# Tables of the last layer cleared bit by bit from SBUF, second layer's rows through PSUM, and the last layer's masks and source comparison moved

## The chip, the core and the metric
The kernel runs on one core of one Trainium2 chip, in fp32. The metric is the device time of one execution in microseconds: 21310.87 us, median of three runs (21305.66 to 21319.04).

## The reference
A graph network of four layers on 12500 nodes (32 features) and 400000 edges, sorted by target `dst`. Each layer gathers features of `src`, makes a message per edge, sums messages by `dst`, and ends in a layer norm with the residual.

```python
# layer 0: per-edge weights from an MLP on edge_attr_32, products with x[src] and edge_attr_4, summed by dst
# layer 1: x[src] times nine edge coefficients (1 + 3 + 5), mixed by W, summed by dst
# layer 2: attention: softmax over each dst's edges, weighted sum of x[src]
# layer 3: relu(relu([x[dst], x[src], edge_attr_16] @ W1f + b1f) @ W2f + b2f) summed by dst ("forward"),
#          the same with the roles of src and dst exchanged, summed by src ("backward"), then a node MLP
x = layernorm(x + aggregate)      # after each layer
```

In layer 3 the backward messages are summed by `src`, which isn't sorted. That sum is what the tables `flows` are for.

## The kernel before, in words
Edges go in G = 625 groups of E = 640, as T = 5 tiles of 128 edges on the partitions. The targets of a group lie in a window of W = 64 nodes, so a sum by `dst` is five matmuls with a one-hot mask (128 edges x 64 nodes), added by VectorE to the node array `S` (L1393). Four rings of buffers (`RING` = 4) stand between loads and work: SP loads indices and edge attributes, POOL gathers node rows with one indirect DMA per tile (L613 in layers 0 to 2). Each engine runs its own program in the order in which it is written, with semaphores between them; a loop body (`groups`) handles four groups. The four layers run one after the other; between two of them the sums are folded, normalized and written as the next table of rows (`fold_nodes`, `between`).

Layer 0. TensorE: `hidden0` (L719), `weights0` (L732), `agg0` (L744). ScalarE: two relus (L1122, L1123), `scale0` (L1135) and the mask `onehot0` by squares and a relu (L1144, L1148). VectorE: the products (from L1435) and sums. At the head of its program, ahead of all that, ScalarE issues 14 DMAs that write zeros to the two tables `flows` (12928 rows of 352 floats each, 36.4 MB together) from a row of zeros in HBM (L1116). SP waits for them only ahead of layer 3 (`flows_zero`).

Layer 1. VectorE makes the mask (`narrow_onehot`, L1383) and three products of the gathered rows `xs` with edge coefficients `sh`, all in SBUF, into `prod` (L1567, L1568, L1571; `prod` stands in the tile `arena`). TensorE sums them over the mask (`agg1`, ten matmuls, L835), ScalarE copies the result out (`out1`, L1215 and L1216), TensorE mixes (`mix1`, L841 and L842), VectorE adds to `S`.

Layer 2 isn't touched, except that it shares `one_hot` with a default argument that leaves it as it is.

Layer 3. Per group POOL issues ten indirect DMAs: five gather the source's features together with its accumulated part from a table (L630), for the group three ahead, and five write the part with the new messages back (L647, `scatter`). Two edges of one tile with the same source mustn't write different sums: `same` (128 x 128 per tile, L1827) marks equal sources, TensorE sums the messages over it (`combine`, L1025), and a reduction of `same` times the lower triangle `tri` (L1833) sends all edges but one to a dump row. VectorE also makes the target mask (L1820), the forward mask (L1383), and adds the combined messages to the gathered part (`add_held`, L1849). TensorE runs `pre` (L978), `srcT` (L964), `second` (L1002, L1004), `fwd_agg` (L1012) and `combine` (L1025); ScalarE `relu3` (L1304), `srcT` (L1298) and `relu_out` (L1311).

```python
                for k in range(T):
                    source(ahead, theirs[k], first)
                    if k == 0:
                        ready(turn)
                    scatter(turn, mine[k])
```

Of the kernel before, what the change touches and what calls it, by code (L numbers as in the profile page):

```python
# [24 lines left out]
P = 128  # L25
T = 5
# [35 lines left out]
def graph_kernel(nc, a, out):  # L62
# [9 lines left out]
    ZEROS = [(lo, min(NB, NT // P + 1 - lo)) for lo in range(0, NT // P + 1, NB)]  # L72
# [4 lines left out]
    with ctx:  # L77
# [99 lines left out]
        back_tmp = sb("back_tmp", [P, 3, T])  # L177
        msg3 = sb("msg3", [P, T, 64])
# [59 lines left out]
        eps = sb("eps", [P, 1])  # L238
        unit = sb("unit", [P, 1])
# [32 lines left out]
        agg_out, mix_mm = counter("agg_out"), counter("mix_mm")  # L272
        waits_passed = sem("waits_passed")
# [9 lines left out]
        index_ready, retired = sem("index_ready"), counter("retired")  # L283
# [4 lines left out]
        row_copied, logit_ready = counter("row_copied"), counter("logit_ready")  # L288
        xt_mm, xt_low, xt_high = counter("xt_mm"), counter("xt_low"), counter("xt_high")
# [97 lines left out]
        def sp_program(sp, wide):  # L387
# [87 lines left out]
            sp.wait_ge(flows_zero, 16 * len(flows) * len(ZEROS))  # L475
# [230 lines left out]
        def pe_program(pe, wide):  # L706
# [121 lines left out]

            def agg1(turn, s, slot, oh):
# [14 lines left out]
            if not wide:  # L844
                agg1(Turn(0, 0, G), 0, 0, 0)
# [4 lines left out]
                groups(pe, 1, G, body)  # L850
                mix1(G - 1)
            else:
                def body(turn):
                    def window(s, node):
# [172 lines left out]

            t0 = Turn(0, 0, G)
# [82 lines left out]
        def act_program(act, wide):  # L1111
            act.preload_act_table(ACT.Sqrt)
            for table in flows:
                view = table.rearrange("(p n) f -> p n f", p=P)
                for lo, n in ZEROS:
                    act.dma_start(view[:, lo:lo + n, :], a["c_zero"].to_broadcast([P, n, ROW])).then_inc(flows_zero, 16)  # L1116
# [23 lines left out]
            def onehot0(turn, first=False):  # L1140
# [5 lines left out]
                if not first:  # L1146
                    act.wait_ge(agg_mm[0], past(turn.g - 1))
                act.activation(onehot[:, turn.c % 2, :, :], apart[:, :, :], ACT.Relu, bias=unit[:, :], scale=-1.0)\  # L1148
                   .then_inc(onehot_ready[0], 1)
# [3 lines left out]
            else:  # L1153
                def body(turn, first=False):
                    relu0(turn)
                    scale0(turn, first)
                    onehot0(turn, first)
# [3 lines left out]
                groups(act, 2, G, body)  # L1161
# [56 lines left out]
            def body(turn):  # L1218
                if not wide:
                    out1(turn.g)  # L1220
                else:
                    windows(act, turn, lambda s, node: out1(s))
            groups(act, 0, G, body)
# [88 lines left out]

            act.wait_ge(stack_zero, 2)
            srcT(Turn(0, 0, G))

            def body(turn):
                relu3(turn)
                srcT(turn.near(1))
                relu_out(turn)
            groups(act, 0, G - 1, body)  # L1320
# [57 lines left out]
        def dve_program(v, wide):  # L1378
# [3 lines left out]
            def one_hot(slot, r):  # L1382
                return v.tensor_tensor(onehot[:, slot, :, :], iota[:, :].unsqueeze(1).to_broadcast([P, T, W]),  # L1383
# [74 lines left out]

            def narrow_onehot(layer, turn, first=False):

                if not first:
                    v.wait_ge(agg_mm[layer], past(turn.g - 1))
                one_hot(turn.c % 2, rel_of(turn)).then_inc(onehot_ready[layer], 1)
# [93 lines left out]
            def products1(turn, first=False):  # L1557
                slot, lap, local = turn.ring(1)
                v.wait_ge(gathered[slot], lap * (16 * T) + 16 * T)
# [5 lines left out]
                x = xs[:, slot, 0:T * 32].rearrange("p (t f) -> p t f", t=T)  # L1565
# [12 lines left out]
            if not wide:  # L1578
                narrow_onehot(1, Turn(0, 0, G), True)
                products1(Turn(0, 0, G), True)  # L1580

                def body(turn):
                    narrow_onehot(1, turn)
# [239 lines left out]
            def same_source(turn):  # L1823
# [322 lines left out]
```

## Time and profile before

| | us |
|---|---|
| median of three runs | 21310.87 |
| the profiled execution, own time | 21230.33 |
| its span, first to last instruction | 21228.4 |
| layer 0: starts of POOL's first and last gather | 95.7 to 4697.1 |
| layer 1: starts of ScalarE's first and last copy L1215 | 4763.6 to 8761.2 |
| layer 3: starts of POOL's first gather and last scatter | 12855.7 to 21007.6 |

The profile is read by stretches, because the four layers have different limits. For a stretch it gives the busy time of each engine and the count of its instructions. POOL's indirect DMAs are the same kind of work in all layers, 15625 in all, so a layer's pace can be read as its length divided by their number. "Idle before" is the time in which an engine had nothing running ahead of an instruction, with what ended it; "issue" means that it waited for nothing that the profile shows.

### The profile page before, as it was taken

Reading aid. Unit: us, or ns where it says so; the run is one execution under the profiler, and the core shown is the slowest. Engines: PE = TensorE matmul, PEld = TensorE weight load, DVE = VectorE, ACT = ScalarE, POOL = GpSimd, SP = SyncE. Lnnn points to the kernel's source line nnn. Section 1 sums busy time; section 2 is a strip of 40 time slices with the busy share of each in tenths; the row PEclk is TensorE's granted clock in tenths of the full one; section 3 lists DMA queues with packets and bytes.
Section 4 is the critical chain, followed back from the end, with each engine's and each line's share of the span. In section 5 each row is a group of like instructions: output and inputs, shape, how many; then the busy total and the mean of one; then the engine's idle time right before and its main releaser. Section 6 shows DMA issues by size and latency. Waiting matters only on the chain.

```text
span 21228.4 us, 320077 instructions
## 1 busy us (share of the span) xinstructions
PE 16566.3 (78%) x71454; PEld 12804.8 (60%) x71454; DVE 10118.2 (48%) x33501; ACT 5075.3 (24%) x13921; POOL 15277.9 (72%) x15653
## 2 busy tenths in 40 slices
PE   0999999997777777766666667777877778778775
PEld 0677777767777777655555554555555555555553
DVE  0788888883333333466666663333333333333333
ACT  0566666650000000122222221111111111111111
POOL 0677777767777777777777776777777777777774
PEclk9999999995555555566556555555555555555555
DMA  8211111111111111122222223222222222222223
GB/s 73 33 27 27 27 27 27 27 27 17 17 17 17 17 17 17 28 41 41 41 41 41 41 41 80 75 75 75 75 75 75 75 75 74 75 75 74 75 75 113
DMA packets 1787660, 1045.44 MB, mean 49 GB/s; under 512 B 1161951, under 2 KB 1566656, under 8 KB 1787458
## 3 DMA queue, kind: packets, MB, share of 16 engines
q1 hardware_dynamic: 1241538, 593.18, 10.9%
q0 software_dynamic: 520000, 415.40, 10.4%
q10 hardware_dynamic: 26080, 36.41, 2.3%
q8 instruction: 14, 0.23, 0.0%
q14 instruction: 28, 0.23, 0.0%
HBM read 977.30 MB, written 102.47 MB: 51 GB/s over the span
## 4 chain that ended last, share of the span: by engine, by line
PE 37%; POOL 28%; issue 16%; DMA 13%; ACTq 2%; DVEq 1%; DVE 1%; ACT 1%; POOLq 0%; SPq 0%
POOL xs L613 18%; PE ps L732 13%; DMA arena<-flows,idx 7%; POOL flows L647 6%; DMA xs<-rows,idx 5%; PE ps L1004 5%; POOL arena L630 4%; PE ps L874 4%; PE ps L744 4%; PE ps L1002 3%; PE ps L964 3%; PE ps L719 2%; ACTq L1116 2%; PE ps L1025 1%; PE ps L1012 1%
## 5 line engine op out<-in xcount | busy, mean ns | idle before, releaser
L613 POOL DMA_INDIRECT xs<-rows,idx x6250 | 6035.1, 966 | 1935.9 <-issue 1879.0
L613 POOL DMA_INDIRECT xs<-in_x,idx x3125 | 2949.8, 944 | 1736.7 <-issue 1247.2
L630 POOL DMA_INDIRECT arena<-flows,idx x3125 | 3131.4, 1002 | 987.4 <-issue 892.2
L647 POOL DMA_INDIRECT flows<-arena,back_idx x3125 | 3104.1, 993 | 966.2 <-issue 949.4
L835 PE MATMUL ps<-onehot,arena 128*128 128x64 f32 (+1 forms) x12500 | 2747.0, 417 | 579.0 <-DVE arena L1571 579.0
L835 PEld LDWEIGHTS ps<-onehot,arena 128*128 128x128 f32 (+1 forms) x12500 | 2630.0, 324 | 729.1 <-DVE arena L1571 716.6
L732 PE MATMUL ps<-w,arena 65*128 65x256 f32 x6250 | 2896.8, 650 | 0.0
L732 PEld LDWEIGHTS ps<-w,arena 65*128 65x128 f32 x6250 | 1997.8, 332 | 654.3 <-DVE arena L1439 202.1
L1393 DVE TENSOR_TENSOR S<-ps,S 32x64 f32 (+1 forms) x1875 | 390.1, 208 | 3576.7 <-PE ps L1012 3569.6
L874 PE MATMUL ps<-ident,xs 128*64 128x128 f32 x6250 | 1401.6, 405 | 666.2 <-DMA xs<-rows,idx 664.4
L964 PE MATMUL ps<-ident,arena 128*32 128x128 f32 x3125 | 768.6, 411 | 1145.4 <-DMA arena<-flows,idx 1143.5
L874 PEld LDWEIGHTS ps<-ident,xs 128*64 128x64 f32 x6250 | 1158.4, 211 | 792.0 <-DMA xs<-rows,idx 574.1
L1004 PEld LDWEIGHTS ps<-w,arena 128*128 128x128 f32 x6250 | 1278.2, 307 | 497.5 <-issue 497.5
L978 PE MATMUL ps<-arena,first 128*128 128x320 f32 x2500 | 1550.6, 776 | 1.3 <-ACT arena L1298 1.3
L1304 ACT ACTIVATE arena<-ps,b 128x320 f32<-128x320 f32 x1250 | 658.8, 527 | 3507.1 <-PE ps L978 3501.2
L964 PEld LDWEIGHTS ps<-ident,arena 128*32 128x32 f32 x3125 | 361.8, 133 | 1837.5 <-DMA arena<-flows,idx 1692.5
L1025 PE MATMUL ps<-msg,arena 128*128 128x32 f32 x6250 | 1463.9, 403 | 0.0
L1025 PEld LDWEIGHTS ps<-msg,arena 128*128 128x128 f32 x6250 | 1379.8, 329 | 104.4 <-issue 101.6
L1004 PE MATMUL ps<-w,arena 128*128 128x64 f32 x6250 | 1390.6, 403 | 0.0
L1567 DVE TENSOR_TENSOR arena<-xs,sh 128x160 f32<-128x160 f32 x625 | 208.0, 333 | 2441.1 <-DMA xs<-rows,idx 2441.1
L1012 PE MATMUL ps<-onehot,msg 128*32 128x64 f32 x6250 | 745.8, 302 | 512.8 <-ACT msg L1311 512.8
L1435 DVE TENSOR_TENSOR arena<-ps,z 128x512 f32<-128x512 f32 x1250 | 607.0, 486 | 970.7 <-PE ps L732 969.1
(177 smaller groups left out, 23343.9 us busy)
## 6 DMA issues: line engine op xcount, KB each, us to landing
dst_row<-in_dst_tp SPq DMA_DIRECT2D x1250, 160.0 KB
arena<-in_src_tp SPq DMA_DIRECT2D x625, 320.0 KB
xs<-rows,idx POOLq DMA_INDIRECT x6250
arena<-in_featT SPq DMA_DIRECT2D x625, 80.0 KB
xs<-in_x,idx POOLq DMA_INDIRECT x3125
arena<-flows,idx POOLq DMA_INDIRECT x3125
flows<-arena,back_idx POOLq DMA_INDIRECT x3125, 2.1
idx<-in_src SPq DMA_DIRECT2D x2500, 2.5 KB
```

What stands on the lines that cost most here:

```text
L613: pool.indirect_dma_start(xs[:, slot, t * w:(t + 1) * w], None, rows[layer][:, :], bass.IndirectOffsetOnAxis(ap=idx[:, slot, t:t + 1], axi ...
L630: pool.indirect_dma_start(xs3[:, slot, at:at + hi - lo], None, flows[slot // 2][:, :], bass.IndirectOffsetOnAxis(ap=idx[:, slot, t:t + 1], ...
L647: pool.indirect_dma_start(flows[slot // 2][:, :], bass.IndirectOffsetOnAxis(ap=back_idx[:, slot, t:t + 1], axis=0), held(slot)[:, t, :], N ...
L732: last = pe.matmul(w_ps[turn.c % 2][t], hidT[0:65, turn.c % 2, t * P:(t + 1) * P], w2[:, :], start=True, stop=True)
L744: last = pe.matmul(agg0_ps, msg0[:, slot, t, :], onehot[:, oh, t, :], start=(t == 0), stop=(t == T - 1))
L835: last = pe.matmul(agg1_ps[k], prod[:, slot, t, lo:hi], onehot[:, oh, t, :], start=(t == 0), stop=(t == T - 1))
L874: last = pe.matmul(logit_ps[buf][0:W, t * P:(t + 1) * P], xs[:, slot, t * 35 + 33:t * 35 + 34].to_broadcast([P, W]), ident[:, :], start=Tr ...
L964: last = pe.transpose(srcT_ps[0:32, t * P:(t + 1) * P], source_row(slot, t), ident[:, :])
L978: pe.matmul(pre_ps[h], first3[:, slot, :], stack[:, slot, h * HALF:(h + 1) * HALF], start=True, stop=True).then_inc(pre_mm, 1)
L1004: last = pe.matmul(lin_ps[:, t * 64:(t + 1) * 64], hidden3[:, t * P:(t + 1) * P], w23[:, :], start=False, stop=(t == T - 1))
L1012: last = pe.matmul(fwd_ps, msg3[:, t, 0:32], onehot[:, 0, t, :], start=(t == 0), stop=(t == T - 1))
L1025: last = pe.matmul(comb_ps[:, t * 32:(t + 1) * 32], same[:, t, :], msg3[:, t, 32:64], start=True, stop=True)
```

## The change
1. Clearing. ScalarE's 14 DMAs at the head are gone. In layer 0, at every fourth group from the third on, 101 times, ScalarE issues two DMAs (one per table, 128 x 352 floats each) from an SBUF tile of zeros, `blank`, which VectorE fills once (`clear_flows`).
2. Layer 1. TensorE multiplies the gathered rows with the identity into PSUM (`rows_to_psum`, 128 x 160, banks 3 and 4 in turn), one group ahead, and VectorE's three products read them there. The mask is made on ScalarE as in layer 0, two groups ahead (`onehot_by_square`).
3. Layer 3. `tri` and `iota` are put into PSUM bank 7 once; VectorE's five reductions and its forward mask read them there. `same` is computed on ScalarE: index to float, five squares of the difference, a relu (`same_source`), behind `relu_out` in its queue. VectorE's rest of it is called `source_index`.

```diff
-            for table in flows:
-                view = table.rearrange("(p n) f -> p n f", p=P)
-                for lo, n in ZEROS:
-                    act.dma_start(view[:, lo:lo + n, :], a["c_zero"].to_broadcast([P, n, ROW])).then_inc(flows_zero, 16)
+            def clear_flows(line, n):
+                for table in flows:
+                    act.dma_start(table.rearrange("(p n) f -> p n f", p=P)[:, bass.ds(line, n), :],
+                                  blank[:, :].unsqueeze(1).to_broadcast([P, n, ROW])).then_inc(flows_zero, 16)
...
+                def clearing(turn):
+                    if turn.c == 2:
+                        clear_flows(turn.i, 1)
+                    body(turn)
...
+            def rows_to_psum(turn):
+                slot, lap, _ = turn.ring(1)
+                pe.wait_ge(gathered[slot], lap * (16 * T) + 16 * T)
+                pe.matmul(bank(3 + turn.c % 2, T * 32), ident[:, :], xs[:, slot, 0:T * 32], start=True, stop=True).then_inc(x_mm, 1)
...
-                def body(turn):
+                def body(turn, last=False):
                     mix1(turn.near(-1).g)
+                    if not last:
+                        rows_to_psum(turn.near(1))
                     agg1(turn, turn.g, turn.c % 2, turn.c % 2)
...
                 def body(turn):
                     out1(turn.g)
+                    onehot_by_square(1, turn.near(2))
...
-                x = xs[:, slot, 0:T * 32].rearrange("p (t f) -> p t f", t=T)
+                x = bank(3 + turn.c % 2, T * 32).rearrange("p (t f) -> p t f", t=T)
...
+            def same_source(turn, first=False):
+                slot, lap, local = turn.ring(3)
+                act.wait_ge(idx_loaded[slot], lap * 16 + 16)
+                act.activation(idx_f[:, :], idx[:, slot, :], ACT.Copy)
+                act.drain()
+                act.wait_ge(attrs[3][slot], local * 48 + 48)
+                for t in range(T):
+                    act.activation(apart3[:, t * P:(t + 1) * P], src_row[:, slot, t * P:(t + 1) * P], ACT.Square,
+                                   bias=idx_f[:, t:t + 1], scale=-1.0)
+                act.drain()
+                if not first:
+                    act.wait_ge(same_used, turn.g)
+                    act.wait_ge(comb_mm, past(turn.g))
+                act.activation(same[:, :, :], apart3.rearrange("p (t e) -> p t e", t=T), ACT.Relu, bias=unit[:, :], scale=-1.0)\
+                   .then_inc(same_ready, 1)
...
-                v.tensor_tensor(same[:, :, :], src_row[:, slot, :].rearrange("p (t e) -> p t e", t=T),
-                                idx[:, slot, :].unsqueeze(2).to_broadcast([P, T, P]), ALU.is_equal).then_inc(same_ready, 1)
...
+                v.wait_ge(same_ready, turn.g + 1)
...
-                    v.tensor_tensor_reduce(out=junk[:, t * P:(t + 1) * P], in0=same[:, t, :], in1=tri[:, :], scale=1.0, scalar=0.0,
+                    v.tensor_tensor_reduce(out=junk[:, t * P:(t + 1) * P], in0=same[:, t, :], in1=tri_ps, scale=1.0, scalar=0.0,
...
-                one_hot(0, rel_of(turn)).then_inc(onehot_ready[3], 1)
+                one_hot(0, rel_of(turn), iota_ps).then_inc(onehot_ready[3], 1)
```

TensorE in layer 1, before, from the loop's first group on (L841 and L842 are `mix1` of the group before, L835 is `agg1`):

```order
L840 REGISTER_ALU
L841 MATMUL ps<-agg_sb,mix 32x64
L842 MATMUL ps<-agg_sb,mix 32x64
L327 REGISTER_ALU
L835 MATMUL ps<-onehot,arena 128x64 x5
L835 MATMUL ps<-onehot,arena 120x64 x5
L839 REGISTER_ALU
L841 MATMUL ps<-agg_sb,mix 32x64
L842 MATMUL ps<-agg_sb,mix 32x64
```

TensorE at the same place after the change (L838 is `rows_to_psum` of the next group, L837 its wait for the gather, L846 is `agg1`):

```order
L851 REGISTER_ALU
L852 MATMUL ps<-agg_sb,mix 32x64
L853 MATMUL ps<-agg_sb,mix 32x64
L837 ISA
L838 MATMUL ps<-xs,ident 128x160
L332 REGISTER_ALU
L846 MATMUL ps<-onehot,arena 128x64 x5
L846 MATMUL ps<-onehot,arena 120x64 x5
L850 REGISTER_ALU
L852 MATMUL ps<-agg_sb,mix 32x64
```

The wait for the next group's gather and one matmul now stand between `mix1` of the group before and `agg1` of this group.

ScalarE in layer 3 before, one group (L1304 is `relu3`, L1298 `srcT`, L1311 `relu_out`):

```order
L1303 ISA
L1304 ACTIVATE arena<-ps,b 128x320
L1303 REGISTER_ALU
L1304 ACTIVATE arena<-ps,b 128x320
L1295 REGISTER_ALU
L1297 REGISTER_ALU
L1298 ACTIVATE arena<-ps 32x640
L1311 ACTIVATE msg<-ps 128x320
```

ScalarE there after the change (L1342, L1336 and L1349 are those three; L1357 copies the index, L1361 squares, L1367 writes `same`):

```order
L1341 ISA
L1342 ACTIVATE arena<-ps,b 128x320
L1341 REGISTER_ALU
L1342 ACTIVATE arena<-ps,b 128x320
L1333 REGISTER_ALU
L1335 REGISTER_ALU
L1336 ACTIVATE arena<-ps 32x640
L1349 ACTIVATE msg<-ps 128x320
L1356 ISA
L1357 ACTIVATE idx_f<-idx 128x5
L1359 ISA
L1361 ACTIVATE xs<-arena,idx_f 128x128 x5
L1367 ACTIVATE arena<-xs,unit 128x640
```

Seven instructions of the next group's comparison stand behind `relu_out`, and ahead of the next group's `relu3`.

## Rows read from the trace of the kernel before
**Rows 1.** Stretches: us, busy us (x instructions) by engine, PEclk, DMA share, GB/s.
```profile
0.00:546.00 546.00, 4.82 (x21) 3.95 (x21) 20.93 (x61) 3.42 (x8) 30.01 (x25) 1.00 0.88 73
1200.00:4600.00 3400.00, 3400.00 (x12275) 2464.96 (x12274) 2886.89 (x7160) 2101.03 (x6653) 2414.06 (x2558) 1.00 0.15 27
5000.00:8700.00 3700.00, 2904.62 (x13862) 2658.20 (x13861) 1280.24 (x2890) 195.81 (x1156) 2819.93 (x2888) 0.50 0.13 17
13000.00:20500.00 7500.00, 5987.35 (x23613) 4253.72 (x23613) 2289.12 (x10367) 1256.90 (x2304) 5745.25 (x5760) 0.52 0.28 75
```

**Rows 2.** Single lines, layers 1 and 3: ns min/median/max, first and last start.
```profile
L613 POOL DMA_INDIRECT xs<-rows,idx x2888: 940/944/1433, 5000.1 to 8698.8; - x193
L630 POOL DMA_INDIRECT arena<-flows,idx x2880: 964/969/1620, 12999.2 to 20498.5; - x192
L647 POOL DMA_INDIRECT flows<-arena,back_idx x2880: 974/976/1597, 13000.4 to 20499.8; - x192
```

**Rows 3.** Lines, 13000 to 20500: xcount | busy, mean ns | idle before.
```profile
L630 POOL DMA_INDIRECT arena<-flows,idx x2880 | 2886.0, 1002 | 876.9 <-issue 823.3 <-DMA flows<-arena,back_idx 48.1 <-DVE arena L1849 5.5
L647 POOL DMA_INDIRECT flows<-arena,back_idx x2880 | 2860.9, 993 | 878.1 <-issue 864.4 <-DMA flows<-arena,back_idx 13.1 <-DVE arena L1849 0.6
L964 PE MATMUL ps<-ident,arena 128*32 128x128 f32 x2880 | 708.4, 411 | 1040.0 <-DMA arena<-flows,idx 1038.3
L1833 DVE CUSTOM_DVE_ANT_0 junk<-arena,tri 128x128 f32<-128x128 f32 x2880 | 672.6, 292 | 65.7
L1827 DVE TENSOR_TENSOR arena<-arena,idx 128x640 f32<-128x640 int32 x576 | 469.8, 816 | 0.0
L1820 DVE TENSOR_SCALAR arena<-dst_row,node_of 64x640 f32<-64x640 int32 x575 | 327.2, 569 | 607.5 <-issue 607.5
L1383 DVE TENSOR_TENSOR onehot<-iota,rel 128x320 f32<-128x320 f32 x576 | 283.6, 492 | 0.1
```

**Rows 4.** Timeline, layer 0: start us, us, engine line, [idle before].
```profile
89.83 453.87 ACTq L1116 DMA_DIRECT2D flows<-in_c_zero  x14
...
107.82 0.90 PE L719 MATMUL ps<-arena,w 64*128 64x160 f32 x4 [59.87 <-DMA sh<-in_edge_attr]
...
543.81 0.52 ACT L1122 ACTIVATE arena<-ps,b 64x320 f32<-64x320 f32 x1 [452.73 <-issue]
...
549.75 0.69 DVE L1435 TENSOR_TENSOR arena<-ps,z 128x512 f32<-128x512 f32 x1 [434.13 <-PE ps L732]
...
579.82 0.51 PEld L719 LDWEIGHTS ps<-arena,w 64*128 64x128 f32 x4 [16.23 <-issue]
...
4711.73 0.69 DVE L1435 TENSOR_TENSOR arena<-ps,z 128x512 f32<-128x512 f32 x1 [0.44 <-issue]
```

**Rows 5.** Groups of ACT, 1200 to 4600.
```profile
L1144 ACT ACTIVATE arena<-iota,rel 128x64 f32<-128x64 f32 x2560 | 666.9, 335 | 87.5 <-issue 87.5
L1148 ACT ACTIVATE onehot<-arena,unit 128x320 f32<-128x320 f32 x511 | 286.7, 561 | 1039.2 <-PE ps L744 1039.2
```

**Rows 6.** Timeline, one load issued by SP.
```profile
2000.06 0.33 SPq L406 DMA_DIRECT2D sh<-in_edge_attr  x1
```

**Rows 7.** Timeline, one group of layer 1.
```profile
6002.78 4.40 PE L835 MATMUL ps<-onehot,arena 128*128 128x64 f32 x20 [0.80 <-DVE arena L1571]
...
6007.61 0.42 PE L841 MATMUL ps<-agg_sb,mix 128*32 128x64 f32 x2 [0.43 <-ACT agg_sb L1216]
...
6009.13 4.40 PE L835 MATMUL ps<-onehot,arena 128*128 128x64 f32 x20 [0.88 <-DVE arena L1571]
```

**Rows 8.** Timeline, one group of layer 3.
```profile
15006.14 0.44 ACT L1311 ACTIVATE msg<-ps 128x320 f32<-128x320 f32 x1 [2.92 <-PE ps L1004]
...
15010.30 2.48 PE L978 MATMUL ps<-arena,first 128*128 128x320 f32 x4
15010.59 0.32 DVE L1849 TENSOR_TENSOR arena<-ps,arena 128x160 f32<-128x160 f32 x1 [2.03 <-PE ps L1025]
...
15011.75 0.53 ACT L1304 ACTIVATE arena<-ps,b 128x320 f32<-128x320 f32 x1 [5.18 <-PE ps L978]
```

More of the change, by code:

```diff
@@ L71, in graph_kernel @@
     K = len(PIECES)
-    ZEROS = [(lo, min(NB, NT // P + 1 - lo)) for lo in range(0, NT // P + 1, NB)]
+    LINES = NT // P + 1
+    PACED = min(LINES, (G - 2) // RING)
     PARTS = [(k, at, min(STEP, lo + size - at)) for k, (lo, size) in enumerate(LAST) for at in range(lo, lo + size, STEP)]
@@ L474, in sp_program @@
             groups(sp, 0, G, layer2)
-            sp.wait_ge(flows_zero, 16 * len(flows) * len(ZEROS))
+            sp.wait_ge(flows_zero, 16 * len(flows) * (PACED + (PACED < LINES) if not wide else 1))
             store(2)
@@ L853, in body @@
                 def body(turn):
+                    rows_to_psum(turn)
                     def window(s, node):
@@ L1026, in combine @@
                 last.then_inc(comb_mm, 1)
+            pe.matmul(bank(7)[:, 0:P], ident[:, :], tri[:, :], start=True, stop=True)
+            pe.matmul(bank(7)[:, P:P + W], ident[:, :], iota[:, :], start=True, stop=True).then_inc(tri_mm, 1)
             t0 = Turn(0, 0, G)
@@ L1138, in scale0, with onehot_by_square @@
                 last.then_inc(scaled, 1)
-            def onehot0(turn, first=False):
+            def onehot_by_square(layer, turn, first=False):
                 act.drain()
@@ L1160, in act_program @@
                     body(Turn(0, g, G), True)
-                groups(act, 2, G, body)
+                groups(act, 2, 2 + RING * PACED, clearing)
+                groups(act, 2 + RING * PACED, G, body)
             def copy_features(n, size):
@@ L1216, in out1, with body @@
                 act.activation(agg_sb[0:120, W:2 * W], bank(1)[0:120, 0:W], ACT.Copy).then_inc(agg_out, 1)
-            def body(turn):
-                if not wide:
+            if not wide:
+                onehot_by_square(1, Turn(0, 0, G), True)
+                onehot_by_square(1, Turn(0, 1, G), True)
+                def body(turn):
                     out1(turn.g)
-                else:
-                    windows(act, turn, lambda s, node: out1(s))
-            groups(act, 0, G, body)
+                    onehot_by_square(1, turn.near(2))
+                groups(act, 0, G - 2, body)
+                out1(G - 2)
+                out1(G - 1)
+            else:
+                groups(act, 0, G, lambda turn: windows(act, turn, lambda s, node: out1(s)))
             simple(1)
@@ L1319, in body @@
                 relu_out(turn)
+                same_source(turn.near(1))
             groups(act, 0, G - 1, body)
@@ L1380, in rel_of, with one_hot @@
                 return rel[:, bass.ds(turn.g * T, T)]
[L1382 to L1383 removed]
+            def one_hot(slot, r, columns=iota):
+                return v.tensor_tensor(onehot[:, slot, :, :], columns[:, :].unsqueeze(1).to_broadcast([P, T, W]),
                                        r.unsqueeze(2).to_broadcast([P, T, W]), ALU.is_equal)
```

48 lines of the change are left out of this document (28 added, 20 removed).

## The prediction
> **What bounds the kernel now.** I read the stretches first, one for each layer, since the four have different limits [rows 1]. In layer 0 (1200 to 4600) PE is busy in all of 3400 us. POOL's 2558 gathers there are 511.6 groups of five, so a group takes 6.646 us, and PE sets it. In layer 1 (5000 to 8700) no engine is full: PE 79%, POOL 76%. But POOL's 2888 gathers have a mean busy time of 2819.93 / 2888 = 976 ns, and one comes every 3700 / 2888 = 1281 ns. So the gap between two is 305 ns. In layer 3, 5760 gathers and scatters take 7500 us, 1302 ns each, and their mean is 5745.25 / 5760 = 997 ns: again 305 ns between them. Almost all idle time ahead of L630 and L647 is "issue", and only 67 us of 1755 are waits for something [rows 3]. So POOL runs its indirect DMAs without a pause in layers 1 and 3, and what shortens one of them shortens the layer.
>
> Now the single DMA. In layer 1 its median is 944 ns, its mean 976. In layer 3 the medians are 969 and 976 [rows 2], the means 1002 and 993 [rows 3]. So most run at one duration and a few much longer, up to 1433 and 1620 ns [rows 2]. In layer 0 the mean is 2414.06 / 2558 = 944 ns, though DVE is busy 85% of the time, against 35% in layer 1 and 31% in layer 3 [rows 1]. How busy DVE is doesn't matter, then. What differs is what it does: in layer 0 its large products have one operand in PSUM, in layer 1 all three and the mask have both in SBUF.
>
> Last the head. DMA share is 0.88 up to 546 us [rows 1]. ScalarE's queue issues the 14 clearing DMAs from 89.83 on for 453.87 us, and its first relu starts at 543.81, though PE's first matmul for it started at 107.82 [rows 4].
>
> **The clearing.** DVE's first product starts at 549.75, its last of this kind at 4711.73 [rows 4]. 624 groups of 6.646 us are 4147 us, so the layer runs as if it had started at 564.7; the 15 us between are part of a later stall, 16.23 us at 579.82, while the clearing still drains [rows 4]. After the change the relu can start when PE's first matmuls end, at 107.82 + 0.90 = 108.7 at the latest, and DVE 5.9 us behind it as now, at 114.6. PE's start at 107.82 itself waited for a load that shared the engines with the clearing. The loads begin when L1116 does, at 89.83; I estimate that DVE starts at 102. Gain 564.7 - 102 = 462 us (450 to 465).
>
> The 202 small DMAs now lie in the layer. Two come at every fourth group, ahead of that group's first relu. A load of 128 rows costs SP 0.33 us [rows 6], so two cost about 0.7 us. ScalarE is busy 2101 of 3400 us and idles 1039.2 / 511 = 2.03 us per group ahead of L1148, waiting for PE [rows 5]. That wait covers them: cost 0. The upper bound is the price of now, 453.87 us for 36.4 MB: 0.18 MB would block 2.25 us, a pair 4.5 us, 2.5 us beyond the cover, 101 times, 250 us. That price was taken with the DMA engines at 0.88; in the layer they are at 0.15, so I take the lower.
>
> **Layer 1.** Moving the rows to PSUM and the mask to ScalarE leaves VectorE no operation there with two tensors in SBUF. If that is what lengthens the gathers, they fall to the median: 32 ns x 3125 = 100 us. Lower bound of the gain 0.
>
> PE gets one more matmul, and its order matters: `agg1` of a group now stands behind the wait for the next group's gather. PE's cycle becomes agg1, ScalarE's copy, mix1, rows_to_psum. From L835's start to L841's is 4.83 us (6002.78 to 6007.61), mix1 takes 2 x 0.42 less overlap, I take 0.5 [rows 7]. The new matmul isn't in the trace. Per column it is like L978: four passes of 320 columns in 2.48 us [rows 8], so two passes of 160 in 0.62; the upper bound is L719's 0.90 us for four passes of 160 [rows 4] together with 0.4 us for two restarts. Sum: 4.83 + 0.5 + 0.62 + 0.2 for the hand-overs = 6.15 us, upper 6.63. POOL's new pace is 5 x (944 + 305) = 6.245 us. So POOL still sets the pace, with 0.1 us of room. DVE's products are not in that cycle, since agg1 of the group before runs beside them. I take 6.255 us and a gain of 95 us; if PE needs 6.63, layer 1 loses (6.63 - 6.406) x 625 = 140 us.
>
> ScalarE's mask costs 666.9 / 512 + 0.56 = 1.86 us per group [rows 5] where it is busy 5% [rows 1], and it is made two groups ahead: 0. In this stretch the granted clock is 0.50, the 1.2 GHz level; a rise to 2.4 GHz would only shorten PE, which doesn't set the pace.
>
> **Layer 3.** The time above the medians is (1002 - 969) x 3125 + (993 - 976) x 3125 = 156 us, the most that can be had. Per group DVE runs L1827 (816 ns), five of L1833 (5 x 292) and L1383 (492), all with two tensors in SBUF: 2.77 us. L1820, one tensor and SBUF only, 569 ns, stays [rows 3]. By busy time 0.83 of the excess would go, 130 us; some small SBUF operations stay too, so I take 120. Bounds: 38 if only L1827 counts (0.82 of 3.34 us), and 156.
>
> The Trainium skill, SBUF — State Buffer, Who interferes with whom, says that a Vector instruction with two SBUF inputs contends with a GpSimd instruction that reads SBUF, that copies and `tensor_scalar` in a two-port mode hold the shared ports, and infers that descriptor generation needs only the write side, so that `tensor_tensor` doesn't stall it. By the inference the gain in layers 1 and 3 would be nothing. The trace speaks against it: layer 1's DVE runs `tensor_tensor` alone and has the long gathers [rows 1, 2].
>
> ScalarE's comparison lies behind `relu_out`. A square of 128 columns: L1144's five of 64 take 1.30 us, L1148's 320 columns 0.56 [rows 5], which is some 1.2 ns a column, so five of 128 take 1.7 us, plus 0.3 for the index. They start when L1311 ends (15006.58) and end near 15008.6, ahead of `comb_mm` (L1849 starts on it at 15010.59) [rows 8]. The relu of 640 columns, 0.56 + 320 x 1.2 ns = 0.95 us, starts on `comb_mm` and ends at 15011.6, when `relu3` could start, 15011.75 [rows 8]. Cover 0.15 us. Without it PE gets later, and PE has 1040 / 576 = 1.8 us per group of waiting for POOL's gather at L964 [rows 3]. DVE waits for `same_ready` from 15010.9 to 15011.6, in place of its own 816 ns: 0.
>
> **Sum.** 462 + 95 + 120 = 677 us. The profiled execution's own time is 21230.33, 2.0 above its span; the median of the runs is 80 us above it, which I take as unchanged: 21310.9 - 677 = 20634 us.
>
> **Rivals.**
> A. The gathers don't get shorter, since something else makes the long ones. Only the clearing gains: 20849. For it: I have no row in which a single DVE operation is seen to lengthen a gather; against it, layer 0's 944 ns under a DVE at 85%.
> B. PE becomes the bound of layer 1. At 6.63 us that is 140 us lost instead of 95 won: 21310.9 - 462 + 140 - 120 = 20869; in the middle, at 6.4, where layer 1 wins 4, 20725. For it: only 0.1 us of room. Against it: nothing but my estimate of the restarts.
> C. The clearing DMAs block ScalarE at their old price: 250 us back, 20884.
> D. Slower than before: in layer 3 the seven new ScalarE instructions come late, and `relu3`, `second` and `combine` behind them. They take 1.7 + 0.3 + 0.95, some 3 us. If all 3 us, and the restarts, added to PE's chain, 1.8 would be covered. It decides where the added delay exceeds 1.8 + 677 / 625 = 2.9 us per group; at 3.3 us, PE loses 1.5 us x 625 = 940, less the 120 which then aren't won: 21310.9 - 557 + 940 = 21694. The gap of 4.0 us between L1311's end and `comb_mm` speaks against it.
> E. All 156 us go and the start is earlier: 20590.
>
> **Chances.** Forecast with E 0.68; B 0.12; A 0.09; C 0.07; D 0.04. For 8 in 10 the range must reach part of the way into B and down to E with some room, as both layers' gains may be undervalued: 20560 to 20770. About 0.2% is what a measurement of this kernel can tell from no change. All but D are faster: faster 0.95, same 0.01, slower 0.04.
>
> **What the profile after would show.** ScalarE's first relu near 100 us, DVE's first product near 102, no stall after it, and DMA share in layer 0 near 0.27; if C holds, PE idle every fourth group. Gathers in layer 1 with a mean of 944 and a pace of 6.25 us per group; if A holds, still 976; if B, idle time ahead of them that isn't "issue", or a longer pace. In layer 3 a mean near 978, and PE still waiting for gathers at srcT. Wrong would be the prediction above all if PE's cycle in layer 1 were over 6.25 us, or if operations with an operand in PSUM lengthen gathers too.

## The result

The changed kernel takes 20564.6 us, the median of four runs (20558.3 to 20570.8), against 21314.5 (21305.7 to 21319.0) before: a ratio of 0.965, interval 0.9637 to 0.9663, 750 us less. The forecast was 20634 in a range of 20560 to 20770.

The stretches of the profiled execution after, one for the head and one for each layer, with the columns of [rows 1]:

```profile
0.00:100.00 100.00, 5.34 (x22) 4.38 (x23) 20.61 (x59) 2.33 (x3) 13.44 (x8) 1.00 0.25 62
1200.00:4200.00 3000.00, 3000.00 (x10833) 2175.21 (x10830) 2547.76 (x6319) 1855.27 (x5871) 2130.57 (x2257) 1.00 0.18 34
4500.00:8100.00 3600.00, 3206.27 (x14998) 2960.86 (x14998) 1033.55 (x2308) 1269.85 (x4614) 2720.92 (x2885) 0.50 0.15 17
8500.00:12000.00 3500.00, 2345.70 (x13324) 1990.60 (x13324) 2216.18 (x8884) 746.61 (x1667) 2653.74 (x2776) 0.59 0.24 41
13000.00:20000.00 7000.00, 5697.16 (x22366) 4044.78 (x22364) 1754.30 (x9279) 2551.62 (x6000) 5336.88 (x5457) 0.52 0.29 76
```

Layer 0 is still PE's, busy in all of 3000 us. In layer 1, 2885 gathers in 3600 us are 1248 ns each, 6.24 us per group, where it was 1281 ns. In layer 3, 5457 in 7000 us are 1283 ns each, where it was 1302.

The timeline of the changed kernel's head, which answers to [rows 4]: start us, us, engine and line, [idle before].

```profile
96.28 0.90 PE L724 MATMUL ps<-arena,w 64*128 64x160 f32 x4 [48.31 <-DMA sh<-in_edge_attr]
97.30 0.52 ACT L1149 ACTIVATE arena<-ps,b 64x320 f32<-64x320 f32 x1 [5.09 <-PE ps L724]
...
105.92 0.69 DVE L1494 TENSOR_TENSOR arena<-ps,z 128x512 f32<-128x512 f32 x1 [0.53 <-ACT vs L1162]
...
113.78 0.89 ACTq L1137 DMA_DIRECT2D flows<-blank  x2
```

ScalarE starts at 97 instead of 544 us, and the first pair of clearing DMAs costs its queue 0.89 us. The single indirect DMAs, in layers 1 and 3, which answer to [rows 2] (ns min/median/max), and the same of layer 2 below the first:

```profile
L618 POOL DMA_INDIRECT xs<-rows,idx x2885: 940/944/961, 4500.0 to 8099.8; - x193
L618 POOL DMA_INDIRECT xs<-rows,idx x2776: 940/944/1262, 8500.2 to 11998.8; - x199
L635 POOL DMA_INDIRECT arena<-flows,idx x2729: 964/968/1275, 13000.1 to 19999.0; - x195
L652 POOL DMA_INDIRECT flows<-arena,back_idx x2728: 974/976/1299, 13001.4 to 19997.7; - x195
```

The medians are those of before. In layer 1 the maximum has come down from 1433 to 961 ns: the long gathers are gone. In layer 3 it is 1275 and 1299 instead of 1620 and 1597: a few are left. The groups of layer 3 in the changed kernel, 13000 to 20000 us, which answer to [rows 3]:

```profile
L652 POOL DMA_INDIRECT flows<-arena,back_idx x2728 | 2686.5, 985 | 832.2 <-issue 814.5 <-DMA flows<-arena,back_idx 15.2 <-DVE arena L1901 2.4
L635 POOL DMA_INDIRECT arena<-flows,idx x2729 | 2650.4, 971 | 831.0 <-issue 783.8 <-DMA flows<-arena,back_idx 35.9 <-DVE arena L1901 11.3
...
L1871 DVE TENSOR_SCALAR arena<-dst_row,node_of 64x640 f32<-64x640 int32 x546 | 313.3, 574 | 576.3 <-issue 576.3
...
L1367 ACT ACTIVATE arena<-xs,unit 128x640 f32<-128x640 f32 x546 | 451.6, 827 | 1164.2 <-PE ps L1043 1164.2
```

From POOL's first indirect DMA of a layer to the end of its last, the traces have, before and after: layer 0 4602.3 and 4143.9 us, layer 1 4003.9 and 3900.4, layer 2 3935.1 and 3941.3, layer 3 8152.9 and 8029.4. The pieces between the layers and the tail add 18.7 us, of which 8.8 stand between layers 1 and 2. With a start that is 1.3 us later, the profiled executions are 659.4 us apart (spans 21228.4 and 20569.0). The medians are 750 apart. Some 90 us of the gain are thus not in these two traces. The profiled execution of the kernel before (21230.3 us) is not one of the four that were timed (21305.7 and more); the one of the changed kernel (20570.8) is.

### The profile page after: what moved, and what is told of

The parts are those of the page before. It is cut to its first block, busy times and chain, and to the rows that moved or that the text cites. A ratio compares the mean times of both kernels' runs of the same rounds, so it can differ in the third digit from the quotient of the medians.

```text
span 20569.0 us, 336007 instructions
## 1 busy us (share of the span) xinstructions
PE 16939.3 (82%) x72708; PEld 13162.0 (64%) x72708; DVE 9378.9 (46%) x32252; ACT 7800.3 (38%) x22046; POOL 15056.8 (73%) x15653
## 4 chain that ended last, share of the span: by engine, by line
PE 42%; POOL 19%; DMA 18%; issue 14%; DVE 3%; DVEq 2%; ACT 1%; POOLq 0%; SPq 0%; ACTq 0%
PE ps L737 14%; DMA xs<-rows,idx 9%; POOL xs L618 9%; DMA arena<-flows,idx 7%; POOL flows L652 6%; PE ps L1022 5%; PE ps L892 4%; POOL arena L635 4%; PE ps L749 4%; PE ps L1020 3%; PE ps L982 3%; PE ps L724 3%; PE ps L838 2%; DVE arena L1624 1%; PE ps L1043 1%
## 5 line engine op out<-in xcount | busy, mean ns | idle before, releaser
L618 POOL DMA_INDIRECT xs<-rows,idx x6250 | 5937.3, 950 | 1940.8 <-issue 1798.9
L635 POOL DMA_INDIRECT arena<-flows,idx x3125 | 3034.8, 971 | 987.7 <-issue 898.0
L846 PEld LDWEIGHTS ps<-onehot,arena 128*128 128x128 f32 (+1 forms) x12500 | 2693.6, 327 | 0.2 <-issue 0.2
L846 PE MATMUL ps<-onehot,arena 128*128 128x64 f32 (+1 forms) x12500 | 2646.3, 409 | 0.0
L1171 ACT ACTIVATE arena<-iota,rel 128x64 f32<-128x64 f32 x6250 | 1628.1, 335 | 219.5 <-issue 218.7
L1175 ACT ACTIVATE onehot<-arena,unit 128x320 f32<-128x320 f32 x1250 | 702.1, 562 | 1226.2 <-PE ps L749 1179.2
L1247 ACT ACTIVATE agg_sb<-ps 128x64 f32<-128x64 f32 x625 | 140.2, 224 | 2387.9 <-PE ps L846 2387.9
```

Source lines behind the costliest of these rows:

```text
L618: pool.indirect_dma_start(xs[:, slot, t * w:(t + 1) * w], None, rows[layer][:, :], bass.IndirectOffsetOnAxis(ap=idx[:, slot, t:t + 1], axi ...
L635: pool.indirect_dma_start(xs3[:, slot, at:at + hi - lo], None, flows[slot // 2][:, :], bass.IndirectOffsetOnAxis(ap=idx[:, slot, t:t + 1], ...
L846: last = pe.matmul(agg1_ps[k], prod[:, slot, t, lo:hi], onehot[:, oh, t, :], start=(t == 0), stop=(t == T - 1))
L1171: act.activation(apart[:, t, :], iota[:, :], ACT.Square, bias=rel[:, bass.ds(turn.g * T + t, 1)], scale=-1.0)
```

## The experiments

Runs 1 to 4, 5 to 8 and 9 to 12 were made on one chip each. The kernel before was timed beside them, with medians of 21254.4, 21265.8 and 21257.4 us. The changed kernel was not, so what is given against it is against the 20564.6 us above; layer 0, which is the same in it and in the runs with its clearing, has 4143.8 to 4145.5 us on all three chips. Layer lengths below are again from POOL's first to its last indirect DMA.

**1 to 3. Each part alone.** The clearing part is the diff's edits of `clear_flows`, `clearing` and `blank`; the layer 1 part `rows_to_psum`, `products1` and ScalarE's one-hot; the layer 3 part the rest.

> The kernel before with the clearing part of the change alone; layers 1 and 3 as before. The whole change gained 750 us in the medians but 659 us between the two profiled executions, and the stages of the traces explain only the 659. Theory 1 (my sum as it stood): the clearing is worth 462 us in the trace and in the times alike, about 20,852 us, and the missing 90 us belong to layer 1 or layer 3. Theory 2: the row of zeros in HBM is slower to read in executions that are not profiled, so that the clearing is worth 457 us in the traces and some 540 in the times, about 20,775 us. Theory 3: the 90 us are spread over everything, then about 20,810 us.

Measured 20768.3 us, ratio 0.977 (0.9753 to 0.9786): 486 us less.

> The kernel before with the layer 1 part alone: rows through PSUM, one-hot on ScalarE. Parts independent: 95 to 104 us less, about 21,213 us, with layer 1's gather at 943 ns on average instead of 977. If the missing 90 us belong here, about 21,120 us. If the parts only work together (rival), within 30 us of 21,314.

Measured 21168.2 us, ratio 0.9958 (0.9944 to 0.9972): 86 us less. Layer 1 took 3901.2 us, its gathers 944 ns on average.

> The kernel before with the layer 3 part alone: tri and iota in PSUM, source comparison on ScalarE. Parts independent: 116 to 124 us less, about 21,195 us, layer 3 at 8,030 us instead of 8,153. If the missing 90 us belong here, about 21,105 us.

Measured 21131.1 us, ratio 0.9942 (0.9925 to 0.9958): 123 us less. Layer 3 took 8026.9 us.

The three gains are 486 + 86 + 123 = 695 us. Against the same runs of before the changed kernel would be 21254.4 - 20564.6 = 690 us faster. The intervals reach some 30 to 35 us to either side of each gain; within them the parts are independent. None of the three theories for the missing 90 us was right as written: on this chip the clearing gives 486, neither 457 nor 540. What differs is the kernel before. Run 2's 86 us are under the 95 to 104 expected, and here too it is the kernel before that varies: its layer 1, 4003.9 us in the trace at the top, took 3991.2 to 3995.4 us in the four runs that leave it as it was (1, 3, 4 and 5), so the part is worth 90 to 95 us there, less some 5 that come back behind the layer. The clearing's block in the trace of the run with the layer 1 part, on this chip:

```profile
90.50 477.17 ACTq L1130 DMA_DIRECT2D flows<-in_c_zero  x14
567.78 0.52 ACT L1136 ACTIVATE arena<-ps,b 64x320 f32<-64x320 f32 x1 [476.03 <-issue]
```

It is 23.3 us longer than the 453.87 of [rows 4], and the median there, 21254.4, is 24.1 us above the profiled execution's 21230.3. The block took 477.11 us in the run with the layer 3 part too.

**4. The same transfers at the head, from an SBUF tile.**

```diff
-act.dma_start(view[:, lo:lo + n, :], a["c_zero"].to_broadcast([P, n, ROW]))
+act.dma_start(view[:, lo:lo + n, :], blank[:, :].unsqueeze(1).to_broadcast([P, n, ROW]))
```

> The kernel before, with the clearing transfers left at the head, in the same number and size, but read from a zeroed SBUF tile instead of one row in HBM. Theory A (the source is what is slow): the queue's packets of the changed kernel moved the same 36.4 MB at 0.5% of the span where the kernel before took 2.3%, so the block at the head shrinks from about 450 us to 100 to 150 us and layer 0 starts 300 to 350 us earlier; in the times, with the missing 85 us gone too, some 20,900 to 20,960 us. Theory B (the writes, or the place of the transfers, are what is slow): the block stays at about 450 us and only the timing of the change brings the gain: 21,230 to 21,314 us.

Measured 20860.2 us, ratio 0.9813 (0.9797 to 0.983): 394 us less. That is 40 us under the range of theory A, which was reckoned from a kernel before of 21314 us.

**5. The same, from 128 rows in HBM.**

```diff
-arrays["c_zero"] = np.zeros((1, 1, (2 * T + 1) * 32), np.float32)
+arrays["c_zero"] = np.zeros((P, 1, (2 * T + 1) * 32), np.float32)
```

> The kernel before, with the clearing transfers at the head as they were and read from HBM as they were, but from 128 rows of zeros, one for each partition's lines, where the kernel before reads one single row for all. Theory A (one row read by everyone is what is slow): the block of transfers shrinks from 454 to 477 us towards the 102 us of the run that read the SBUF tile, and the time falls by 300 to 390 us, to some 20,900 us. Theory B (any source in HBM costs a second pass, the single row is not special): the block stays above 400 us and the time within 60 us of the kernel before.

Measured 20885.2 us, ratio 0.9822 (0.9806 to 0.9839): 381 us less. The block and the first relu behind it, from the timelines of the run from the tile and of the run from 128 rows:

```profile
90.77 102.46 ACTq L1117 DMA_DIRECT2D flows<-blank  x14
193.33 0.52 ACT L1123 ACTIVATE arena<-ps,b 64x320 f32<-64x320 f32 x1 [101.31 <-issue]
```

```profile
90.56 111.64 ACTq L1116 DMA_DIRECT2D flows<-in_c_zero  x14
202.31 0.52 ACT L1122 ACTIVATE arena<-ps,b 64x320 f32<-64x320 f32 x1 [110.50 <-issue]
```

Theory A holds in both. The writes are the same 36.4 MB in the same 14 transfers, and the block is 102 to 112 us instead of 454 to 477. On the chip of run 4 that is 477 - 102 = 375 us; most of the other 19 is the stall of PE behind the block (16.23 us in [rows 4], 16.3 in run 2), which run 4 doesn't have. HBM as a source isn't slow either: one row read for every line of both tables is. The page's line of this queue (packets, MB, the packets' time as a share of 16 engines), before and then for the run from 128 rows, says the same:

```profile
q10 hardware_dynamic: 26080, 36.41, 2.3%
```

```profile
q10 hardware_dynamic: 26080, 36.41, 0.5%
```

On the chip of runs 1 and 4, the source brings 394 us of the clearing's 486, and laying the transfers into the layer the other 92.

**6. Layer 1's products from SBUF again.**

```diff
-x = bank(3 + turn.c % 2, T * 32).rearrange("p (t f) -> p t f", t=T)
+x = xs[:, slot, 0:T * 32].rearrange("p (t f) -> p t f", t=T)
```

> The changed kernel, but layer 1's products read the gathered rows from SBUF again; TensorE still makes its copy into PSUM and the products still wait for it, so order and waits are those of the change and only the operand moves. My step (products with two SBUF inputs lengthen the gathers that start beside them): layer 1's gathers go from 943 ns on average to about 970, layer 1 gets 70 to 104 us longer, 3,970 to 4,005 us. Rival (the gain came from the order or from ScalarE's one-hot): layer 1 stays within 20 us of 3,900.

Measured 20745.3 us, ratio to before 0.9754 (0.9738 to 0.977), 181 us above the changed kernel. Layer 1 took 4080.5 us, 180 more. The sign is my step's, the size is 1.7 times its upper end. The timeline of this run, layer 1, POOL and DVE (rows of DVE and POOL between them left out where the dots stand), shows a single DVE operation lengthen a gather:

```profile
6005.76 0.65 DVE L1621 TENSOR_TENSOR arena<-xs,sh 128x480 f32<-128x480 f32 x1
6005.84 1.39 POOL L618 DMA_INDIRECT xs<-rows,idx  x1 [0.31 <-issue]
...
6007.54 0.94 POOL L618 DMA_INDIRECT xs<-rows,idx  x1 [0.30 <-issue]
...
6012.26 0.65 DVE L1621 TENSOR_TENSOR arena<-xs,sh 128x480 f32<-128x480 f32 x1
6012.55 1.19 POOL L618 DMA_INDIRECT xs<-rows,idx  x1 [0.30 <-issue]
```

The reader is to add start and length. The product ends at 6006.41, the gather beside it at 6007.23, 0.82 us later. The next pair: 6012.91 and 6013.74, 0.83 us later. The first gather starts 0.08 us into the product and takes 1.39 us, the second 0.29 us into it and takes 1.19. So a gather that starts while a product with two SBUF inputs runs behaves as if it waited for the product's end, less some 0.13 us that it can do before. Over the stretch 4400 to 8100 of this run, a product begun earlier stood across 457 of 2834 gathers and lengthened each by 346 ns on average, 158 us; all others together have under 3 us of excess. In the kernel before, the starts fall into the products as often but nearer to their ends: some 505 of layer 1's 3125 gathers were over 25 ns longer than the median, by 195 ns on average, 99 us. What an operation costs is thus set by where the starts fall in it. That is why undoing the edit costs 180 us and not 104.

**7. Layer 1's one-hot on VectorE again**, products from PSUM.

```diff
-onehot_by_square(1, turn.near(2))
+v.wait_ge(agg_mm[1], past(turn.g - 1))
+one_hot(turn.c % 2, rel_of(turn)).then_inc(onehot_ready[1], 1)
```

> The changed kernel, but layer 1's one-hot is made on VectorE again, from two SBUF tables; the products still read PSUM. In the kernel before, the trace puts some 90 of 96 us of long gathers beside the products, and 2.4 us beside a one-hot alone. Theory 1 (each costs what was found beside it): layer 1 gets 0 to 15 us longer. Theory 2 (a one-hot costs whenever a gather starts beside it, 160 ns as in layer 2, and what it hit before was chance): between 20 and 90 us longer, by how the two cycles fall.

Measured 20569.4 us, ratio to before 0.9674 (0.9658 to 0.969); layer 1 took 3900.8 us, 0.4 more than in the changed kernel. POOL's group in layer 1 (4500 to 8100) of run 6 and then of run 7:

```profile
L618 POOL DMA_INDIRECT xs<-rows,idx x2759 | 2761.0, 1001 | 840.7 <-issue 840.7
```

```profile
L618 POOL DMA_INDIRECT xs<-rows,idx x2885 | 2722.1, 944 | 879.4 <-issue 789.5 <-DVE arena L1622 89.9
```

Theory 1 by its number; but it isn't proof that a one-hot is harmless. In run 7's stretch 4400 to 8100 the one-hot was running at the start of 0 of 2964 gathers: POOL's pace of 6.24 us holds the group's cycle in step, and the one-hot always falls behind a start.

**8 and 9. Layer 3's parts undone one by one.** Run 8 reads tri and iota from SBUF (in the first two lines `...` stands for the arguments that stay), run 9 makes the source comparison on VectorE and leaves ScalarE's `same_source` out:

```diff
-v.tensor_tensor_reduce(..., in1=tri_ps, ...)
+v.tensor_tensor_reduce(..., in1=tri[:, :], ...)
...
-one_hot(0, rel_of(turn), iota_ps).then_inc(onehot_ready[3], 1)
+one_hot(0, rel_of(turn)).then_inc(onehot_ready[3], 1)
```

> The changed kernel, but layer 3's masked sum and its one-hot read tri and iota from SBUF again; the source comparison stays on ScalarE. In the kernel before, 20.4 us of long gathers and scatters lay beside the masked sum and one-hot, 88.2 us beside the chain that began with the source comparison. Theory 1: layer 3 is 15 to 30 us longer than 8,029. Theory 2 (every operation with two SBUF inputs that lies in the same place of the cycle costs, and the masked sum is 5 of them in each group): 60 to 150 us longer. Rival: nothing, the comparison alone had cost.

Measured 20609.2 us, ratio to before 0.9691 (0.9675 to 0.9707), 45 above the changed kernel; layer 3 took 8069.1 us, 39.7 more. That lies between the two theories' ranges.

```diff
+v.wait_ge(comb_mm, past(turn.g))
+v.tensor_tensor(same[:, :, :], src_row[:, slot, :].rearrange("p (t e) -> p t e", t=T),
+                idx[:, slot, :].unsqueeze(2).to_broadcast([P, T, P]), ALU.is_equal).then_inc(same_ready, 1)
```

> The changed kernel, but layer 3's source comparison is made on VectorE again (two SBUF operands, on the group it is used for); masked sum and one-hot keep their tables in PSUM. My step (the comparison's two SBUF inputs were the largest part, 88 us of long gathers and scatters beside the chain that it begins): layer 3 gets 60 to 110 us longer than 8,029. Rival (moving the tables had been enough, or only the earlier place of the comparison counts and the operations' lengths do not matter): within 20 us.

Measured 20663.8 us, ratio to before 0.9721 (0.9706 to 0.9736), 99 above the changed kernel; layer 3 took 8133.9 us, 104.5 more. POOL's groups in this run, 13000 to 20000:

```profile
L634 POOL DMA_INDIRECT arena<-flows,idx x2693 | 2703.2, 1004 | 820.0 <-issue 764.6 <-DMA flows<-arena,back_idx 48.1 <-DVE arena L1881 7.3
L651 POOL DMA_INDIRECT flows<-arena,back_idx x2693 | 2656.9, 987 | 820.9 <-issue 804.7 <-DMA flows<-arena,back_idx 15.5 <-DVE arena L1881 0.6
```

Both parts were needed; undone singly they cost 39.7 + 104.5 = 144 us of layer 3, where all of it brought 123.5, since each moves the places of the others: beside the source comparison lie 102 us of excess in the kernel before and 119 in run 9, beside the target mask 30 in the kernel before, 32 in the changed one, 37 in run 8 and 20 in run 9.

**10. TensorE's copy in layer 1 made twice.**

```diff
+for k in range(2):
     last = pe.matmul(bank(3 + turn.c % 2, T * 32), ident[:, :], xs[:, slot, 0:T * 32], start=True, stop=True)
```

> The changed kernel, but TensorE copies each group's rows into PSUM twice in layer 1. One copy keeps it some 0.9 us per group, and in the trace it idles 0.68 us per group, 0.21 of it for a gather. Theory 1 (the change left TensorE less room than one more copy): the period goes from 6.24 to between 6.46 and 6.93 us, layer 1 gets 140 to 430 us longer. Theory 2 (TensorE is far from being the bound and its idle time is larger than the records show): layer 1 stays within 20 us of 3,900.

Measured 20717.0 us, ratio to before 0.9746 (0.9731 to 0.976), 152 above the changed kernel; layer 1 took 4043.0 us, 142.6 more, at 6.47 us per group, the lower edge of theory 1. PE's groups in layer 1 (4500 to 8100), first of the changed kernel, then of this run with its stretch:

```profile
L838 PE MATMUL ps<-xs,ident 128*128 128x160 f32 x1154 | 519.9, 554 | 123.3 <-DMA xs<-rows,idx 112.0
...
L852 PE MATMUL ps<-agg_sb,mix 128*32 128x64 f32 x1152 | 241.0, 312 | 270.2 <-ACT agg_sb L1248 270.2
```

```profile
L839 PE MATMUL ps<-xs,ident 128*128 128x160 f32 x2220 | 796.8, 514 | 0.0
...
L854 PE MATMUL ps<-agg_sb,mix 128*32 128x64 f32 x1110 | 232.0, 313 | 260.1 <-ACT agg_sb L1250 260.1
```

```profile
4500.00:8100.00 3600.00, 3339.95 (x15525) 3142.08 (x15524) 992.40 (x2217) 1222.05 (x4440) 2619.65 (x2778) 0.50 0.13 17
```

In the changed kernel PE is busy 3206.27 / 577 = 5.56 us per group and waits 0.47 for ScalarE's copy, which is its cycle of 6.03 us; it waits another 123.3 / 577 = 0.21 us for the gather. That 0.21 is all the room there is. With two copies this wait is 0.0, and 3339.95 / 555.6 + 0.47 = 6.48 us sets the pace: rival B made real.

**11 and 12. More of the same.** In the changed kernel's layer 2 the one-hot L1442 still has two SBUF inputs, and the long gathers left there lie beside it. Run 11 puts iota into free columns of bank 5. Run 12 makes layer 3's target mask an operation with one operand in PSUM, too:

```diff
-one_hot(turn.c % 2, rel_of(turn)).then_inc(onehot_ready[2], 1)
+one_hot(turn.c % 2, rel_of(turn), bank(5)[:, W:2 * W]).then_inc(onehot_ready[2], 1)
...
-v.tensor_scalar(stack[64:128, slot, :], dst_row[64:128, slot, :], node_col, None, ALU.is_equal)
+v.scalar_tensor_tensor(stack[64:128, slot, :], dst_row[64:128, slot, :], node_col,
+                       iota_ps[64:128, 1:2].to_broadcast([64, E]), ALU.is_equal, ALU.mult)
```

> The changed kernel, and layer 2's one-hot reads iota from PSUM too (one TensorE copy before the layer, into free columns of bank 5). In the changed kernel's layer 2, 247 of 3,052 gathers are over 25 ns longer than the rest, 39 us together, nearly all beside the one-hot. If the rule of two SBUF operands holds: layer 2 goes from 3,941 to about 3,903 us, the time from 20,565 to about 20,527. Rival (the one-hot only marks the place in the cycle and another operation is the cause): within 8 us of 20,565.

Measured 20528.1 us (20520.5 to 20531.3), ratio to before 0.9655 (0.9642 to 0.9668); layer 2 took 3907.9 us, 33.4 less.

> The same, and layer 3's target mask, now a comparison of one SBUF operand with a scalar in VectorE's fast mode, becomes an operation with its second operand in PSUM (multiplied by a column that is 1), which takes longer for itself. The 30 us of long operations left in layer 3 all lie beside the mask. If only the kind of operand counts: another 20 to 30 us less, about 20,500 us, although the mask itself takes twice as long. Rival (the longer mask delays the chain of layer 3): equal to the run without it, or slower.

Measured 20497.6 us (20494.1 to 20500.0), ratio to before 0.9642 (0.9629 to 0.9655); layer 3 took 7996.9 us, 32.5 less. Layer 2's gathers (8500 to 12000) in the changed kernel and in run 11, then layer 3 (13000 to 20000) in run 12:

```profile
L618 POOL DMA_INDIRECT xs<-rows,idx x2776 | 2653.7, 956 | 846.1 <-issue 820.2 <-DMA idx<-in_src 14.3 <-DVEq L1757 11.6
```

```profile
L618 POOL DMA_INDIRECT xs<-rows,idx x2799 | 2647.7, 946 | 853.0 <-issue 817.7 <-DVEq L1760 23.2 <-DMA idx<-in_src 12.2
```

```profile
L652 POOL DMA_INDIRECT flows<-arena,back_idx x2740 | 2676.0, 977 | 835.6 <-issue 820.1 <-DMA flows<-arena,back_idx 14.6 <-DVE arena L1905 0.9
L635 POOL DMA_INDIRECT arena<-flows,idx x2740 | 2654.5, 969 | 834.3 <-issue 795.7 <-DMA flows<-arena,back_idx 30.8 <-DVE arena L1905 7.9
...
L1874 DVE SCALAR_TENSOR_TENSOR arena<-dst_row,node_of,ps 64x640 f32<-64x640 int32 x548 | 485.8, 887 | 578.3 <-issue 578.3
```

The means are now within 1 ns of the medians of [rows 2], 969 and 976. The mask takes 887 ns instead of 574, and the kernel gets faster: the slower operation doesn't hold POOL up.

What the mask did in the changed kernel differs from run 6. Of layer 3's 6250 indirect DMAs 224 were over 25 ns longer than their median, 32.2 us together. In 149 of them, 24.4 us, the mask was running when the DMA started. In the other 75, 7.8 us, no VectorE operation was; the mask began 0.33 us or more into the DMA, as in this pair from its timeline (rows of PE and ScalarE between them left out):

```profile
12798.84 1.06 POOL L652 DMA_INDIRECT flows<-arena,back_idx  x1 [0.30 <-issue]
...
12799.23 0.55 DVE L1871 TENSOR_SCALAR arena<-dst_row,node_of 64x640 f32<-64x640 int32 x1 [0.93 <-issue]
```

The mask ends at 12799.78 and the scatter 0.12 us later. It also goes the other way: a mask that begins 0.48 to 0.7 us into a DMA is itself lengthened, from its usual 553 to up to 787 ns. The comparison with two SBUF inputs (L1827, 815 ns) began 0.3 to 0.6 us into 137 DMAs in the kernel before, and not one of them was lengthened. So operations with two SBUF inputs hold up a DMA only at its start, and this operation with one input at a second place, too. Run 12 beats both kernels, by 67 us the changed one.

## Why the prediction was right, and where it was off

**The clearing: 462 forecast, 457 in the traces.** The sum was right and its reason incomplete. I counted the block as a matter of place: it stood at the head and would be hidden. Runs 4 and 5 show that most of it was the price of reading one HBM row; from another source it would have been 102 to 112 us even at the head. The start is 105.92 instead of 102 because the first gather had to land. No DVE stall stands behind it, as I said. Rival C used "the price of now" for the bytes, but that price belonged to the old source: the first pair costs 0.89 us, the median of the 101 pairs 0.83, and the wait behind L1148 covered it. The DMA share in layer 0 is 0.18 and not the 0.27 that I expected, for the same reason.

**The runs' 80 us: the term that was mis-sized.** The forecast came true narrowly: 20564.6 is 4.6 us above the lower end of its range, and one of the four runs, at 20558.3, lies below it. "The median of the runs is 80 us above it, which I take as unchanged" made the forecast 70 us too high: 21230.3 - 677 = 20553 would have been near the measured 20565. Measured, 84 us stood between the kernel before's median and its profiled execution, 24 us on the chip of runs 1 to 4, and none in the changed kernel (20570.8 profiled, 20564.6 median). On that chip the block's own lengthening, 23.3 us, explains it. That the 84 us of the first comparison are a block of some 538 us is the same argument carried further; no trace of such an execution exists, so it stays inferred.

**Layer 1: 95 forecast, 103.5 in the traces, 86 in the times of run 2.** The cause was the products' operands (run 6). The one-hot's move to ScalarE brought nothing measurable (run 7); I hadn't separated the two. Layer 0's gathers of 944 ns were weaker evidence than I took them for: VectorE has products with two SBUF inputs there too (L1420 and L1421 of the kernel before), and 383 of 2557 gathers start in one of them, but none of these products lasts more than 0.143 us past the start. The traces' 103.5 hold some luck, since the same layer took 9 to 13 us less in runs 1, 3, 4 and 5; 95 is near what these give. PE's cycle was 6.03 us, against an estimated 6.15, and POOL set the pace with 0.21 us of room instead of 0.1. The 0.2 us for hand-overs and the 0.4 us for restarts had no row; PE's idle time before L838 is the wait for the gather and nothing else. The new matmul takes 0.90 us per group by itself instead of 0.62, but overlaps the others: PE's busy time per group rose from 2904.62 / 577.6 = 5.03 to 5.56 us, by 0.53. The forecast took 10 ns per group of handover that don't occur: the pace is 5 x (944 + 305), 6.24 us. Back in the piece between layers 1 and 2 came 8.8 us; it is 57 to 59 us in the runs without the layer 1 part, 62 to 66 in those with it, 76.9 with two copies, so it goes with how late PE runs behind the last gather. That is a reading, not a test.

**Layer 3: 120 forecast, 123.5 in the traces, 123 in run 3.** I sized the gain by busy time: 0.83 of the excess. It came out near by luck, since busy time wasn't the rule. The excess comes from operations that stand across a start, and the remaining 32 us lay beside L1871, the target mask with one SBUF input and a scalar, a quarter of them at its second place. I had let it stay as 569 ns of busy time among others. Run 12 removed them. ScalarE's seven new instructions did no harm, against rival D: `relu3` (L1342) waits for PE as before, and PE still for the gathers.

**The rivals.** A falls with run 6. B didn't happen, but run 10 shows how near it was. C falls by the 0.89 us. D by run 3. E, all 156 us gone, is run 12: layer 3 went from 8152.9 to 7996.9 us.

On who holds up whom the Trainium skill, SBUF — State Buffer, Who interferes with whom, says that the shared ports are locked for a whole instruction by whoever issued first, and the other is fully blocked. This case's trace agrees: the gathers of run 6 end 0.82 us behind the product's end. I took the long gathers beside `tensor_tensor` as speaking against its inference that such an operation does not stall descriptor generation. That was a misreading. The section also says that two SBUF inputs contend with a GpSimd instruction that reads SBUF, and a gather reads `idx` there. L1621 adds 0.45 us to the gather at 6005.84, but only because it runs at the gather's start; begun later in a DMA, such operations added nothing (0 of 137 for L1827), while the mask did (75 of 138). The traces thus fit the inference. Which step of a DMA stands at either place no run shows.

## What to carry to other kernels

When a queue's operations follow each other without a pause, compare the median of one with its mean: the difference times the count is what something else adds, and the operations that were running at the start of the long ones, or began within them, name it. One operand in PSUM can be worth more than a shorter instruction on VectorE, and how much it is worth depends on the phase of two cycles, so measure it in place and don't add up single undoings. A block of transfers is priced by its source as well as its bytes and its place: ask first whether every packet reads the same row.

## What the runs showed of the hardware that was not expected

- Reading one 1.4 KB row of HBM for all lines of a 36.4 MB fill took 454 us in the profiled execution of the kernel before and 477 in those of runs 2 and 3; the same fill from 128 rows took 112 us, from an SBUF tile 102. The kernel before, which pays for it, has medians of 21254, 21257 and 21266 us on three chips, and of 21314 in the first comparison.
- A gather that starts under a VectorE operation with two SBUF inputs is held until that operation ends, as the sums in run 6 show; gathers that start some 40 ns ahead of L1621 there have no excess. The mask of layer 3, one SBUF input and a scalar, holds up a DMA at its start and, when it begins 0.33 to 0.48 us into it, once more. One operand in PSUM takes the effect away completely: 0 of 2965 gathers in the changed kernel's layer 1 are over 25 ns longer than the rest.
- The granted clock in layer 0 can't be taken from its column. It reads 1.00 there, before the first record of the clock. The matmuls of 160 columns take 552 ns in layer 0 and 554 ns (L838, above) in layer 1, where it reads 0.50, the 1.2 GHz level; so layer 0 ran at that level too. The row of layer 0, 1200 to 4200, changed kernel:

```profile
L724 PE MATMUL ps<-arena,w 64*128 64x160 f32 x1808 | 409.5, 552 | 0.0
```
